# The product with M one head further behind the projections in three of four groups

### What does this kernel compute?

```python
x: (16, 112, 512)   ctx: (16, 375, 128)   H, K, D_CQ, D_C, R = 16, 128, 384, 128, 64
q_hk   = (layernorm(x) @ Wq.T).reshape(B, S, H, K)
q_big  = einsum('bshk,hkq->bshq', q_hk, w_kc_q)          # 128 -> 384 per head
q_big  = q_big * cos + rotate_half(q_big) * sin
q_r    = einsum('bshq,hqr->bhsr', q_big, W_qr)
k_r    = einsum('bld,hdr->bhlr', rope(ctx), W_kr)
scores = einsum('bhsr,bhlr->bhsl', q_r, k_r)             # softmax, context, Wo, residual
x      = x + tanh(g0) * attention;   x = x + tanh(g1) * experts(layernorm(x))
```

### Which lines change?

The lag of the product with M becomes three heads in the second to fourth groups and stays two in the first. The loop of these groups has 19 iterations. q_rope gets a third buffer, and VectorE waits for the product three heads back before it writes one. To make room, M's raw weights lie in x buffers 4 to 6, and the load of x batch 4 waits until M is folded for all heads.

```diff
+NQR = 3
+def context_lag(g):
+    return 2 if g == 0 else NQR
...
         x_sb = [sb(f"x_sb{i}", [S, C]) for i in range(NX)]
+        w_m = x_sb[GB:GB + NF]
...
-            q_rope = [turn_sb(f"q_rope{i}", [QW, QC, GT]) for i in range(2)]
+            q_rope = [turn_sb(f"q_rope{i}", [QW, QC, GT]) for i in range(NQR)]
             q_sin = turn_sb("q_sin", [QW, QC, GT])
-            w_m = [turn_sb(f"w_m{i}", [R, Q + D]) for i in range(NF)]
...
             def load_x(b):
+                if b == GB:
+                    sp.wait_ge(s_m, H)
...
-                for h in range(H + 2):
+                for h in range(H + context_lag(g)):
                     if h < H:
                         project(g, h)
...
-                    if h >= 2:
-                        to_context(g, h - 2)
+                    if h >= context_lag(g):
+                        to_context(g, h - context_lag(g))
...
             def latent(n):
-                rope, half = q_rope[n % 2], QW // 2
+                rope, half = q_rope[n % NQR], QW // 2
...
-                    if n >= 2:
-                        dve.wait_ge(s_qd, n - 1)
+                    if n >= NQR:
+                        dve.wait_ge(s_qd, n - NQR + 1)
```

More of the change, by code:

```diff
@@ L109 @@
 R_TOP, R_LEFT, R_MASK, R_CHOSEN, R_SHIFT, R_EACH, R_RANKED, R_POS, R_COUNT = 1, 3, 4, 5, 6, 7, 13, 16, 17
-NF, NO, NX, NW, NV, NP = 3, 4, 8, 2, 4, 4
+NF, NO, NX, NW, NV, NP, NQR = 3, 4, 8, 2, 4, 4, 3
 NE, NROW, NXE, NY, NC = 3, 12, 5, 3, 4
@@ L472, in load_wm @@
                         sp.wait_ge(s_m, h - NF + 1)
-                    sp.dma_start(w_m[h % NF][:], a["w_m"][h]).then_inc(s_wm_ld[h % NF], 16)
+                    sp.dma_start(w_m[h % NF][0:R, 0:Q + D], a["w_m"][h]).then_inc(s_wm_ld[h % NF], 16)
             def store_m(h):
@@ L581, in sync @@
                         finish(step, b)
-                    if h >= 2:
-                        load_mw(g * H + h - 2 + NW)
+                    if h >= context_lag(g):
+                        load_mw(g * H + h - context_lag(g) + NW)
                     for step, b in between(g, 2 * h + 1 - STORE_LAG):
                         finish(step, b)
-                for slot in range(2 * (H + 2) - STORE_LAG, 2 * (H + 2)):
+                for slot in range(2 * (H + context_lag(g)) - STORE_LAG, 2 * (H + context_lag(g))):
                     for step, b in between(g, slot):
@@ L749, in fold_m @@
                 for c in range(QC):
-                    m = pe.matmul(bank[6][0:QW, c * D:(c + 1) * D], w_m[h % NF][:, c * QW:(c + 1) * QW],
-                                  w_m[h % NF][:, Q:Q + D], start=True, stop=True)
+                    m = pe.matmul(bank[6][0:QW, c * D:(c + 1) * D], w_m[h % NF][0:R, c * QW:(c + 1) * QW],
+                                  w_m[h % NF][0:R, Q:Q + D], start=True, stop=True)
                 m.then_inc(s_m, 1)
@@ L771, in to_context @@
                     pe.wait_ge(s_radd, QC * n + c + 1)
-                    m = pe.matmul(bank[5][:, 0:GT], m_w[n % NW][:, c, :], q_rope[h % 2][:, c, :],
+                    m = pe.matmul(bank[5][:, 0:GT], m_w[n % NW][:, c, :], q_rope[n % NQR][:, c, :],
                                   start=(c == 0), stop=(c == QC - 1))
@@ L1266, in vector @@
                         finish(step, b)
-                    if h >= 2:
-                        to_context(g * H + h - 2)
+                    if h >= context_lag(g):
+                        to_context(g * H + h - context_lag(g))
                     for step, b in between(g, 2 * h + 1):
@@ L1678, in latent @@
             def latent(n):
-                o = q_rope[n % 2]
+                o = q_rope[n % NQR]
                 for c in range(QC):
```

### Where does the old version spend its time?

The page is one execution under the profiler, slowest core; times in us unless marked ns, Lnnn a source line. Parts: engine busy times, 40 slices in busy tenths (PEclk is TensorE's granted clock), DMA queues, the critical chain, the costliest instruction groups (busy, mean ns, idle before and its releaser), DMA issues. The chain is left out here.

```text
span 1662.5 us, 24948 instructions
## 1 busy us (share of the span) xinstructions
PE 1449.5 (87%) x7674; PEld 1168.6 (70%) x7674; DVE 1173.8 (71%) x2542; ACT 684.4 (41%) x1563; POOL 917.7 (55%) x915
## 2 busy tenths in 40 slices
PE   7998999999799999799999979785599899898684
PEld 5666887777587777578777757563498788787452
DVE  5877891598795188899148876563477788787597
ACT  3333770111474011177101135340377677676431
POOL 4554550277753057755017773033677777777388
PEclk9999999999999999999999999997699999999797
DMA  7988204555101555310355501425588999999986
GB/s 240 310 296 289 96 6 139 185 164 175 42 16 40 198 169 166 114 30 6 123 185 171 164 15 55 164 66 165 175 284 298 319 336 321 312 303 309 358 341 264
DMA packets 157229, 308.05 MB, mean 185 GB/s; under 512 B 31391, under 2 KB 66809, under 8 KB 155257
## 3 DMA queue, kind: packets, MB, share of 16 engines
q1 hardware_dynamic: 131752, 241.76, 43.8%
q0 software_dynamic: 25344, 64.69, 11.8%
HBM read 236.72 MB, written 71.80 MB: 186 GB/s over the span
## 5 line engine op out<-in xcount | busy, mean ns | idle before, releaser
L1682 POOL TENSOR_TENSOR q_rope<-q_rope,q_sin 128x448 f32<-128x448 f32 x192 | 219.3, 1171 | 154.9 <-DVE q_sin L1096 154.5
L1688 POOL TENSOR_TENSOR prob<-prob,row_inv 128x375 f32<-128x375 f32 x201 | 162.4, 811 | 135.0 <-DVE row_inv L1118 134.9
L772 PE MATMUL bank<-q_rope,m_w 128*128 128x448 f32 x384 | 163.2, 563 | 32.5 <-DVE q_tl L1102 20.0
L1742 POOL DMA_INDIRECT x_g<-xn_dram,t_rows x140 | 148.8, 1063 | 46.8 <-issue 39.3
L1749 POOL DMA_INDIRECT parts<-y_sb,t_rows x140 | 141.4, 1010 | 50.4 <-issue 32.9
L1703 POOL DMA_INDIRECT table<-entry,pos_i x128 | 124.8, 975 | 75.5 <-DVE count L1206 45.2
L1096 DVE TENSOR_TENSOR q_sin<-bank,sin_q 128x448 f32<-128x448 f32 (+1 forms) x256 | 157.9, 617 | 4.0
L1476 ACT ACTIVATE prob<-bank,row_max 128x375 f32<-128x375 f32 x224 | 128.5, 574 | 39.6 <-DVE row_max L1110 39.0
L1161 DVE SCALAR_TENSOR_TENSOR x_sb<-bank,tanh_g,x_sb 112x512 f32<-112x512 f32 x16 | 11.1, 742 | 182.8 <-PE bank L676 182.8
L797 PE MATMUL bank<-ident,prob 128*125 128x128 f32 x672 | 117.0, 284 | 25.5 <-DVE prob_t1l L1131 9.6
L1668 POOL TENSOR_SCALAR ln_stats<-ln_stats 112x1 f32<-112x1 f32 x32 | 7.5, 235 | 233.7 <-DVE ln_stats L1147 216.4
(11 more groups left out here) (297 smaller groups left out, 4549.6 us busy)
## 6 DMA issues: line engine op xcount, KB each, us to landing
w_gu<-in_w_gu SPq DMA_DIRECT2D x64, 512.0 KB, 4.6
p_in<-parts SPq DMA_DIRECT2D x14, 2048.0 KB, 9.9
w_dp<-in_w_dp SPq DMA_DIRECT2D x64, 256.0 KB, 6.2
m_w<-m_dram SPq DMA_DIRECT2D x48, 192.0 KB, 2.4
wq_s0h<-wq_dram SPq DMA_DIRECT2D x24, 256.0 KB
wq_s0l<-wq_dram SPq DMA_DIRECT2D x24, 256.0 KB
wq_s1h<-wq_dram SPq DMA_DIRECT2D x24, 256.0 KB
wq_s1l<-wq_dram SPq DMA_DIRECT2D x24, 256.0 KB
```

What stands on the lines that cost most here:

```text
L772: m = pe.matmul(bank[5][:, 0:GT], m_w[n % NW][:, c, :], q_rope[h % 2][:, c, :], start=(c == 0), stop=(c == QC - 1))
L1682: pool.tensor_tensor(o[:, c, :], o[:, c, :], q_sin[:, c, :], ALU.add).then_inc(s_radd, 1)
L1688: pool.tensor_tensor(prob[i][:], prob[i][:], row_inv[:, i:i + 1].to_broadcast([P, L]), ALU.mult)\
L1742: pool.indirect_dma_start(x_g[x % NXE][0:size, t, :], None, xn2_dram, bass.IndirectOffsetOnAxis(ap=t_rows[x % NROW][0:size, t, 0:1].bitcas ...
```

### What were the times without the change?

| | |
|---|---|
| median of three runs | 1665.46 us |
| profiled execution, its own time | 1664.36 us |
| its span | 1662.5 us |
| TensorE busy | 1449.5 us (87%) |
| VectorE busy | 1173.8 us (71%) |
| GpSimd busy | 917.7 us (55%) |
| ScalarE busy | 684.4 us (41%) |
| mean granted TensorE clock | 0.957 |

### What did the forecast say?

The prediction took TensorE to bound the projection stages of the last three groups. From 1665.5 us it took 7.5 us for the earlier last rotations and added 1 us for VectorE, giving 1659 us, range 1652 to 1666.

### Did it help?

New time over old: 1.0053, so slower.

| | before | after |
|---|---|---|
| median | 1665.23 us (18 runs) | 1675.34 us (18 runs) |
| profiled execution, its own time | 1664.36 us | 1677.19 us |
| its span | 1662.5 us | 1675.4 us |
| TensorE busy | 1449.5 us | 1451.5 us |
| VectorE busy | 1173.8 us | 1177.1 us |

The ratio is 1.0053, with a 95% interval of 1.0032 to 1.0075. The change costs 5 to 12 us; a gain of 6.5 us was forecast. Busy time hardly moves, so the loss is waiting. Lines of the kernel after stand seven further on than those of before: L779 is the product with M, L681 to L683 are the other products, L1109 is q_tl, the low part.

What follows compares the result with a forecast made beforehand.

Steps and rivals of the forecast that it cites:

- TensorE has nothing left to run in the idle time at a stage's end: Before the last head's product with M: TensorE idles 6.26 us (second group) and 6.2 us (third), with nothing left to run.
- The low part orders the products, and the lag does not alter that.: A product with M waits for the previous one's low part, written behind VectorE's rotations and routing, whatever the lag.
- the small waits of 3.8 us: Waits before L772, 3.8 us in a group, should mostly stay.
- The last rotation starts 2.49 us earlier: One product with M moves from before the last latent projection to behind it, so the last rotation starts 2.49 us earlier.
- VectorE may not keep up: At a group's start one iteration lacks the product with M; VectorE, with the routing, could cost up to 1 us per group.
- The stage shrinks by as much as the idle time.: At a stage's end: idle time shrinks to about 3.8 us and the stage by 2.49 us; three groups give 7.5 us.
- The stage's end is on the path.: The 2.49 us saved in each of three projection stages was taken off the kernel's time in full, 7.5 us.
- The memory part costs nothing.: The later load of x batch 4 costs nothing, as all of M is folded by then.
- The last product of 4.37 us is either paced by additions or at a lower clock.: Last product takes 4.37 us instead of 2.49, expected to stay; at best it gives 1.9 us per group, 5.6 us more.
- the way to a slower kernel that the prediction named: Denser matmuls could lower the granted clock from 0.97 to 0.90 over three stages, costing 24 us; slower by over 1%: 0.03.

### Why was the prediction wrong?

The main cause of the slowdown is the end of each of the three projection stages. With a lag of three, two products with M stand behind VectorE's last placing of tokens (routing work) instead of one. Both use bank 5, and each result has to be taken out of it, by ScalarE's copy (the high part) and VectorE's subtraction (the low part), before the next product may start. That adds 3.84 us in the third group (20.96 us in place of 17.11 from the last latent projection to the first scores), and 11.4 us in all three. Of these, 8.8 us reach the first tile's normalisation in the attention stage, which began 20.13 to 20.17 us after the last latent projection began and now begins 22.74 to 23.27 us after it. With head 14's product in a bank of its own, the rest of the change as it was, the kernel took 1666.53 us, ratio 1.0009 (0.9985 to 1.0033), and the added step was gone: 17.13 us to the scores in the third group.

- *TensorE has nothing left to run in the idle time at a stage's end, while VectorE rotates the last head and GpSimd adds.* This is the step that failed. The row of the wait named the low part of head 14, written by VectorE, as what ended it, and that was not followed to what held it up. VectorE had rotated the last head by 693.5 us and then spent 4.1 us on the routing before it subtracted the low part at 697.62 us. Whatever product stands next waits for this, with any number of rotated heads ready. So the wait stayed at 6.25 us with a ready product behind it.
- *The low part orders the products, and the lag does not alter that.* This was said, and used only for the small waits of 3.8 us. The same rule holds at the stage's end, where it turns a product meant to fill the wait into one that follows it.
- *The last rotation starts 2.49 us earlier, as one product fewer stands before it.* Here the sum had its saving. The last latent projection came 0.26 us earlier, counted from head 2. TensorE got ahead by up to 2.1 us and lost it by head 6; in the third group it did so in a wait for the low part that grew from 0.49 to 1.61 us. With three such waits a stage taken away, by putting the low part ahead of the placing, the kernel still took 1675.06 us (1.0050 of before); other waits for VectorE came in their place. That VectorE may not keep up was priced at up to 1 us a group, and at 1 us for all three in the sum; 2.2 us of the 2.49 us were lost in each group.
- *The stage shrinks by as much as the idle time.* With head 14's product in its own bank the idle time did shrink to 4.00 us, from 6.24, near the 3.8 that was forecast, and yet the stretch from the last latent projection to the scores stayed at 17.13 us. Filling the idle time is worth nothing by itself: the last head has to be ready earlier, and it was not.
- *The stage's end is on the path.* Only for a lengthening. With the low part taken ahead of the last placing in the kernel before, the scores began 4.6 to 6.0 us earlier after the last latent projection and the kernel took 1666.74 us (1.0007 of before), as TensorE then waited 6.49 us for GpSimd, which was still scattering. This does not speak against the forecast saving: a last rotation that really came 2.49 us earlier would bring the placing behind it forward too, and with it GpSimd's scatters, which wait for the placing. No run reached that state. A lengthening counts from GpSimd's last scatter on: in the third group 3.1 of the 3.84 us.
- *The memory part costs nothing.* Right: alone it gave 1.0004 (0.9980 to 1.0028).
- *The last product of 4.37 us is either paced by additions or at a lower clock.* It is the clock; that the last product would stay so slow did not come true. In the kernel after, it is head 14's product that stands behind the idle time. The product behind the 6.25 us wait ran at a granted clock of 0.50, which is 1.2 GHz, for 4.82 us, although GpSimd's three additions had ended 2.2 us before it began, and the next and last one at 1.00, 2.4 GHz, for 2.49 us. In the stretches below (kernel after, third group) the first is the wait, the others are the two products. The clock as a whole went from 0.957 to 0.954, too little to count, so the way to a slower kernel that the prediction named was not the one taken.

```profile
700.00:706.00 6.00, 0.48 (x2) 0.00 (x0) 5.80 (x9) 0.54 (x1) 5.46 (x5) 0.94 0.14 33
706.70:711.60 4.90, 4.82 (x6) 1.85 (x6) 0.00 (x0) 0.01 (x1) 3.68 (x5) 0.50 0.02 1
712.80:716.00 3.20, 2.49 (x6) 1.06 (x6) 0.00 (x1) 0.54 (x1) 2.50 (x3) 1.00 0.16 45
```

The Trainium skill, page "TensorE: Matmul & The Clock Gate", section "What's actually happening", names the same two states of 1.2 and 2.4 GHz and says that idling brings the lower one. The trace agrees: 0.50 stands right behind the wait of 6.25 us.

The added 11.4 us to the scores, or 8.8 us to the first normalisation, less 0.8 us of head start in three groups, give 8.0 to 10.6 us, against 5 to 12 us by the interval. The profiled execution shows 12.9 us. Of this, 9.8 us lie in the three projection stages and 3.3 us in the first group's attention, which the change of the lag does not touch: there VectorE waited 2.92 us for context rows, in place of 0.87. The memory part is not what lengthened it, as alone it left that stage at 142.6 us (142.5 before, 145.9 after); why the rows came later stays open.

### What carries over to other kernels?

A wait that names an engine's result has to be followed to what that engine did just before it: here the low part was late because of routing work ahead of it in VectorE's order, and no extra buffer of inputs helps against that. Deepening a software pipeline by one stage moves work from the front to the drain; with one result bank each added step cost product, copy and subtraction in series here. With a second bank it cost nothing, and gained nothing either, because the front got ahead by 0.26 us only. Before pricing an idle time, ask which other engine is behind at its end: as long as the placing came no earlier, GpSimd's scatters set a floor under which earlier scores were worth nothing.

### What did the runs show of the hardware?

VectorE's multiplication of two SBUF tiles of 112 x 512 took 0.76 to 0.78 us in the middle of a stage and 2.83 to 2.84 us at its end, in all three groups of the kernel before. At the end it meets three additions that GpSimd runs back to back. Both engines in the kernel before, third group:

```profile
692.81 3.29 POOL L1682 TENSOR_TENSOR q_rope<-q_rope,q_sin 128x448 f32<-128x448 f32 x3
693.83 2.83 DVE L1200 TENSOR_TENSOR scratch_e<-scratch_e,rank_sb 112x512 f32<-112x512 f32 x1
```

It began during the first addition and ended 0.56 us after the third. In mid-stage, at 608.97 us, it took 0.78 us, and one of GpSimd's additions beside it took 1.61 us in place of 1.16. The Trainium skill, page "SBUF — State Buffer", section "Who interferes with whom", says that a VectorE instruction with two SBUF inputs contends with a GpSimd instruction that reads SBUF, that the shared ports are an exclusive lock, and that the order of issue decides who blocks. The trace agrees. It shows more: VectorE's instruction did not end between the additions, but only behind the third. The 2.1 us that it took longer are part of the long wait. No run took this away.

Each of GpSimd's scatters of 112 rows takes 0.94 us and the next starts 1.25 us after it, so that the eight of a batch hold that engine for 9.7 us (697.85 to 707.50 us in the kernel before, third group), and the first tile's normalisation stood behind them.
